# Regions cut into slots of 128 rows, and the list of expert blocks made in two parts

**Profile.** How to read it: one execution, slowest core, us unless ns; L and a number is a source line. 1 busy time by engine, 2 the same in 40 slices (tenths; PEclk the granted TensorE clock), 3 DMA queues, 4 the chain that set the end, 5 groups by cost and what they waited for, 6 DMA issues and landing times.

```text
span 570.6 us, 10145 instructions
## 1 busy us (share of the span) xinstructions
PE 439.5 (77%) x2728; PEld 373.0 (65%) x2728; DVE 260.4 (46%) x1169; ACT 189.2 (33%) x424; POOL 238.1 (42%) x336
## 2 busy tenths in 40 slices
PE   5799999999999999998200077778777677778872
PEld 5688999999999999997200055556555465557651
DVE  3345666666667666656620023343343433332341
ACT  3355455545554544552100022222222222222220
POOL 3222555555665555545620013444443433433342
PEclk9899999999999999999555557798998978875786
DMA  4340111111211111001123344455454545444440
GB/s 154 126 158 20 57 35 46 43 48 57 57 57 56 57 57 38 29 29 38 57 84 113 103 117 117 130 137 140 128 135 128 137 126 135 131 112 113 118 104 0
DMA packets 43844, 50.35 MB, mean 88 GB/s; under 512 B 6938, under 2 KB 38364, under 8 KB 43787
## 3 DMA queue, kind: packets, MB, share of 16 engines
q1 hardware_dynamic: 37806, 36.98, 24.1%
q0 software_dynamic: 5984, 12.74, 6.3%
HBM read 33.06 MB, written 18.39 MB: 90 GB/s over the span
## 4 chain that ended last, share of the span: by engine, by line
PE 54%; DMA 15%; SPq 13%; issue 8%; DVE 3%; POOL 3%; ACT 1%; POOLq 0%; DVEq 0%
PE chain_ps L804 10%; DMA out_dram<-block_out,block_rows 8%; DMA block_rows<-sorted_rows 6%; PE pair_ps L756 6%; PE pair_ps L757 5%; PE pair_ps L758 5%; PE pair_ps L784 5%; PE pair_ps L867 4%; SPq L300 3%; PE h_ps L854 3%; PE ax_ps L765 3%; SPq L332 2%; SPq L303 2%; SPq L301 2%; PE route_ps L825 2%
## 5 line engine op out<-in xcount | busy, mean ns | idle before, releaser
L432 POOL DMA_INDIRECT out_dram<-block_out,block_rows x91 | 88.8, 976 | 182.4 <-DVE block_out L622 169.3
L722 ACT ACTIVATE block_hid<-h_ps,block_up 128x128 f32<-128x128 f32 x182 | 56.8, 363 | 223.5 <-PE h_ps L854 221.5
L423 POOL DMA_INDIRECT sorted_rows<-rows,dest x64 | 62.9, 982 | 72.0 <-DVE dest L567 57.3
L617 DVE SCALAR_TENSOR_TENSOR block_sum<-pair_ps,block_rows 128x128 f32<-128x128 f32 x91 | 31.9, 351 | 112.5 <-PE pair_ps L867 112.5
L867 PE MATMUL pair_ps<-down_sb,block_hid 128*128 x364 | 76.5, 341 | 0.0
L854 PE MATMUL h_ps<-block_xt,block_up 128*128 128x128 f32 x364 | 70.5, 328 | 0.0
L804 PE MATMUL chain_ps<-w_sb,h_t 128*128 128x128 f32 x512 | 67.5, 275 | 0.0
L704 ACT ACTIVATE h_t<-pair_ps 128x512 f32<-128x512 f32 x64 | 38.2, 597 | 87.0 <-PE pair_ps L758 87.0
L804 PEld LDWEIGHTS chain_ps<-w_sb,h_t 128*128 128x128 f32 x512 | 64.7, 191 | 3.0
L867 PEld LDWEIGHTS pair_ps<-down_sb,block_hid 128*128 128x128 f32 x364 | 56.8, 223 | 13.3 <-issue 5.3
L845 PE MATMUL turn_ps<-ident,block_rows 128*128 128x128 f32 x46 | 16.8, 365 | 62.2 <-DMA block_rows<-sorted_rows 62.2
(11 more groups left out here) (130 smaller groups left out, 732.0 us busy)
## 6 DMA issues: line engine op xcount, KB each, us to landing
block_rows<-sorted_rows SPq DMA_DIRECT2D x91, 130.0 KB, 2.1
block_up<-in_pair_up SPq DMA_DIRECT2D x91, 129.0 KB, 2.1
x_sb<-in_x SPq DMA_DIRECT2D x16, 256.0 KB, 3.0
sorted_rows<-empty_rows SPq DMA_DIRECT2D x29, 130.0 KB, 1.9
down_sb<-in_pair_down SPq DMA_DIRECT2D x1, 3584.0 KB, 13.9
out_dram<-block_out,block_rows POOLq DMA_INDIRECT x91
sorted_rows<-rows,dest POOLq DMA_INDIRECT x64, 2.7
w_raw<-in_gnn_w SPq DMA_DIRECT2D x1, 512.0 KB, 5.0
```

The lines of the kernel that those rows point to most:

```text
L423: nc.gpsimd.indirect_dma_start(out=sorted_rows, out_offset=bass.IndirectOffsetOnAxis(ap=dest[group % 2][:, b:b + 1], axis=0), in_=rows[r][ ...
L432: nc.gpsimd.indirect_dma_start(out=out, out_offset=bass.IndirectOffsetOnAxis(ap=block_rows[r][:, ID_AT:ID_AT + 1].bitcast(u32), axis=0), i ...
L722: last = nc.scalar.activation(block_hid[j % 2][:, t * P:(t + 1) * P], block_hid_ps[j % 2][:, t * P:(t + 1) * P], ACT.Gelu, bias=block_up[r ...
```

**Old kernel.**

| what | value |
|---|---|
| time, median of 3 runs | 579.11 us (576.98 to 582.41) |
| the profiled execution's own time, and its span | 572.37 us, 570.6 us |
| busy: PE, DVE, ACT, POOL | 439.5, 260.4, 189.2, 238.1 us (77%, 46%, 33%, 42%) |
| chain that ended last | PE 54%, DMA 15%, SyncE's queue 13%, issue 8% |
| store of a block, `out_dram` (L432, POOL) | 91 times, mean 976 ns |
| 400 to 450 us: PE busy, granted clock, DMA share, rate | 37.31 of 50 us, 0.93, 0.49, 133 GB/s |
| a load of 128 rows (130 KB), of a pair's weights (129 KB), issue to landing | 2.1 us each (median) |

**Reference program.**

```python
def gnn(x, adj, S, W1, W2, W3):                  # called with x = layernorm(x), S = adj
    h = relu(einsum('nm,bmh->bnh', adj * S, x @ W1))      # 128 -> 256
    h = relu(einsum('nm,bmh->bnh', adj * S, h @ W2))      # 256 -> 512
    return einsum('nm,bmh->bnh', adj * S, h @ W3)         # 512 -> 128

def moe(tokens, router_w, w1, b1, w2, b2):
    probs = softmax(tokens @ router_w.T)
    rw, re = top_k(probs, 2)
    rw = rw / maximum(rw.sum(-1, keepdims=True), 1e-12)
    combine = zeros((N, 8)).at[arange(N)[:, None], re].set(rw)
    out = tokens
    for e in range(8):
        y = gelu(tokens @ w1[e] + b1[e], approximate=False) @ w2[e] + b2[e]
        out = out + combine[:, e:e + 1] * y
    return out

x = x + gnn(layernorm(x), adj, adj, W1, W2, W3)
x = x + moe(layernorm(x), router_w, w1, b1, w2, b2)
```

**Modification.** The regions are made of slots of 128 rows that lie on whole multiples of 128, 66 to a region, and a slot's number alone gives both its rows and its pair (the number divided by 66, by a multiply and a shift in the register), so a block needs one value of the list where it needed two. The list is made in two parts. The first is worked out in the last group's step, from the rows of the first 13 groups, and holds 25 slots that are full by then. The second is worked out when all groups are placed and holds the full slots that are left and each region's last, partly filled slot. The blocks of the first list begin right behind the last group's graph work, and the routing and placing of the groups 14 and 15 is worked in between the blocks 0 to 8. SyncE and TensorE read eight values of the list into registers at once, without the run-time check of their bounds. The empty rows behind the regions are written from ScalarE's queue, two at a time behind the gelu of the blocks 12 to 25, and SyncE waits for them before block 37. There are 12 buffers for rows and results instead of 6, 8 for a pair's weights, one PSUM bank instead of two for the turned block, and 92 blocks instead of 91.

```diff
...
     TOP = 2
     PAIRS = E * (E - 1) // 2
     TOKENS = GROUPS * T
-    BLOCKS = TOKENS // P + PAIRS - 1
-    STRIDE = TOKENS + P
-    NOWHERE = PAIRS * STRIDE
+    BLOCKS = TOKENS // P + PAIRS
+    SLOTS = TOKENS // P + 2
+    NOWHERE = PAIRS * SLOTS - 1
+    EARLY_GROUPS = 13
+    EARLY = EARLY_GROUPS * T // P - (PAIRS - 1)
+    LISTS = ((0, EARLY), (EARLY, BLOCKS))
+    SURE = TOKENS // P - (PAIRS - 1)
+    CLASSES = (PAIRS, 2 * PAIRS)
+    AT_ONCE = 8
...
-    BLOCK_BUFS = 6
+    BLOCK_BUFS = 12
+    UP_BUFS = 8
     ROUND = 1.5 * 2.0 ** 30
+    LIST_BEHIND = 10
+    FILL_BEHIND = 12
+    FILLS_AT_ONCE = 2
...
-        sorted_rows = nc.dram_tensor("sorted_rows", [NOWHERE + P, ROW], f32, kind="Internal").ap()
+        sorted_rows = nc.dram_tensor("sorted_rows", [(NOWHERE + 1) * P, ROW], f32, kind="Internal").ap()
+        sorted_slots = sorted_rows.rearrange("(v p) w -> v p w", p=P)
...
-        block_xt_ps = [turn_ps, ax_ps]
+        block_xt_ps = ax_ps
         block_hid_ps = h1_ps
         block_y_ps = pair_ps
-        list_ps = chain_ps
+        list_ps = [h1_ps[1], chain_ps]
...
+        def up_landed(j):
+            return (j // UP_BUFS + 1) * DONE
+
+        def list_of(j):
+            return 0 if j < EARLY else 1
+
+        def chunk_of(j):
+            low, high = LISTS[list_of(j)]
+            if (j - low) % AT_ONCE:
+                return None
+            return slice(j - low, min(j - low + AT_ONCE, high - low))
+
+        def load_slots(engine, j):
+
+            _, values = nc.values_load_multi_w_load_instructions(
+                listed[list_of(j)][0:1, chunk_of(j)], engines=[engine], min_val=0, max_val=NOWHERE,
+                skip_runtime_bounds_check_because="the smaller of NOWHERE and a sum that is not below zero")
+            return values
+
+        def pair_of(slot):
+
+            return (slot * 993) >> 16
+
+        assert all((v * 993) >> 16 == v // SLOTS for v in range(NOWHERE + 1))
...
-            def load_block(j):
-                r = j % BLOCK_BUFS
+            def load_block(j, slot):
+                r, u = j % BLOCK_BUFS, j % UP_BUFS
                 if j >= BLOCK_BUFS:
                     sp.wait_ge(block_stored[r], block_landed(j - BLOCK_BUFS))
-                first = sp.value_load(listed[0:1, 1, j:j + 1], min_val=0, max_val=NOWHERE)
                 sp.dma_start(block_rows[r][:],
-                             sorted_rows[bass.ds(first, P), :]).then_inc(block_rows_loaded[r], DONE)
-                pair = sp.value_load(listed[0:1, 0, j:j + 1], min_val=0, max_val=PAIRS - 1)
-                sp.dma_start(block_up[r][:],
-                             pair_up[bass.ds(pair, 1)].rearrange("o p h -> (o p) h")).then_inc(block_up_loaded[r], DONE)
+                             sorted_slots[bass.ds(slot, 1)].rearrange("o p w -> (o p) w")
+                             ).then_inc(block_rows_loaded[r], DONE)
+                if j >= UP_BUFS:
+                    sp.wait_ge(block_hid_ready, j - UP_BUFS + 1)
+                sp.dma_start(block_up[u][:],
+                             pair_up[bass.ds(pair_of(slot), 1)].rearrange("o p h -> (o p) h")
+                             ).then_inc(block_up_loaded[u], DONE)
...
-            sp.wait_ge(ends_known, 1)
-            for group in range(GROUPS - ROW_BUFS, GROUPS):
-                sp.wait_ge(rows_placed[group % ROW_BUFS], rows_landed(group))
-            for q in range(PAIRS):
-                end = sp.value_load(ends_int[0:1, q:q + 1], min_val=0, max_val=NOWHERE - P)
-                sp.dma_start(sorted_rows[bass.ds(end, P), :], empty_rows[:]).then_inc(ends_filled, DONE)
-            sp.wait_ge(nowhere_filled, DONE)
-            sp.wait_ge(ends_filled, PAIRS * DONE)
-            sp.wait_ge(list_ready, 1)
+            slots_at = ()
             for j in range(BLOCKS):
-                load_block(j)
+                if j == 0:
+                    sp.wait_ge(nowhere_filled, DONE)
+                    for group in range(EARLY_GROUPS - ROW_BUFS, EARLY_GROUPS):
+                        sp.wait_ge(rows_placed[group % ROW_BUFS], rows_landed(group))
+                    sp.wait_ge(list_ready, 1)
+                if j == EARLY:
+                    for group in range(GROUPS - ROW_BUFS, GROUPS):
+                        sp.wait_ge(rows_placed[group % ROW_BUFS], rows_landed(group))
+                    sp.wait_ge(list_ready, 2)
+                if j == SURE:
+                    sp.wait_ge(ends_filled, PAIRS * DONE)
+                if chunk_of(j) is not None:
+                    slots_at, chunk_at = load_slots(mybir.EngineType.SP, j), j
+                load_block(j, slots_at[j - chunk_at])
...
                 if 2 <= s:
                     place_rows(s - 2)
-            for j in range(BLOCKS):
+            second_scales(GROUPS - 1)
+            power(GROUPS - 2)
+            store_block(0)
+            residual(GROUPS - 1)
+            token_ids(GROUPS - 1)
+            store_block(1)
+            store_block(2)
+            place_rows(GROUPS - 2)
+            store_block(3)
+            store_block(4)
+            power(GROUPS - 1)
+            store_block(5)
+            place_rows(GROUPS - 1)
+            for j in range(6, BLOCKS):
                 store_block(j)
...
+            def list_slots(i):
+
 
                 def link(instruction):
-                    links[0] += 1
+                    list_links[0] += 1
                     instruction.then_inc(list_link, 1)
...
+                    dve.wait_ge(list_link, list_links[0])
+
+                n = CLASSES[i]
+                groups = (EARLY_GROUPS, GROUPS)[i]
+                dve.wait_ge(ends_moved, groups)
+                if i == 1:
+                    nc.vector.tensor_copy(ends_int[:], ends[0:1, :]).then_inc(ends_known, 1)
                 link(nc.vector.tensor_tensor(counts[:], ends[:], region[:], ALU.subtract))
...
+                link(nc.vector.tensor_scalar(rounded[:], counts[:], -(P - 1) / 2.0, ROUND, ALU.add, ALU.add))
+                link(nc.vector.tensor_scalar(full[:], rounded[:], -ROUND, 1.0 / P, ALU.add, ALU.mult))
+                if i == 0:
+                    nc.vector.tensor_copy(slots[0][:], full[:])
+                    nc.vector.tensor_scalar(begin[0][:], region[:], 1.0 / P, None, ALU.mult)
+                    link(nc.vector.tensor_copy(sums[0][:, PAD:PAD + n], full[:]))
+                else:
+                    nc.vector.tensor_tensor(slots[1][:, 0:PAIRS], full[:], listed_full[:], ALU.subtract)
+                    nc.vector.scalar_tensor_tensor(begin[1][:, 0:PAIRS], region[:], 1.0 / P, listed_full[:],
+                                                   ALU.mult, ALU.add)
+                    link(nc.vector.scalar_tensor_tensor(begin[1][:, PAIRS:], region[:], 1.0 / P, full[:],
+                                                        ALU.mult, ALU.add))
+                    link(nc.vector.tensor_copy(sums[0][:, PAD:PAD + n], slots[1][:]))
+                now, reach = 0, 1
+                while reach < n:
+                    link(nc.vector.tensor_tensor(sums[1 - now][:, PAD:PAD + n], sums[now][:, PAD:PAD + n],
+                                                 sums[now][:, PAD - reach:PAD + n - reach], ALU.add))
+                    now, reach = 1 - now, reach * 2
+                upto = sums[now][:, PAD:PAD + n]
+                nc.vector.tensor_tensor(first[i][:, 0:n], begin[i][:], slots[i][:], ALU.add)
+                link(nc.vector.tensor_scalar(passed[i][:], upto, block_at[:], None, ALU.is_le))
+                link(nc.vector.tensor_reduce(found[i][:], passed[i][:], axis=AX, op=ALU.add))
+                nc.vector.tensor_tensor(first[i][:, 0:n], first[i][:, 0:n], upto, ALU.subtract)
+                link(nc.vector.tensor_scalar(is_class[i][:], class_ids[:, 0:n + 1], found[i][:], None, ALU.is_equal))
+                link(nc.vector.tensor_tensor(class_first[i][:], is_class[i][:], first[i][:], ALU.mult))
+                link(nc.vector.tensor_reduce(own_first[i][:], class_first[i][:], axis=AX, op=ALU.add))
+                nc.vector.tensor_scalar(listing[i][:], own_first[i][:], block_at[:], float(NOWHERE),
+                                        ALU.add, ALU.min).then_inc(listing_done, 1)
+                if i == 0:
+                    link(nc.vector.tensor_tensor(listed_full[:], full[:], upto, ALU.subtract))
+                    link(nc.vector.tensor_scalar(listed_full[:], listed_full[:], float(EARLY), 0.0, ALU.add, ALU.max))
+                    link(nc.vector.tensor_tensor(listed_full[:], listed_full[:], full[:], ALU.min))
+
+            def list_out(i):
+                dve.wait_ge(listing_turned, i + 1)
+                nc.vector.tensor_copy(listed[i][:], list_ps[i][0:1, 0:P]).then_inc(list_ready, 1)
...
+                if s == GROUPS - 1:
+                    list_slots(0)
...
+                if s == GROUPS - 1:
+                    list_out(0)
...
-            list_blocks()
+            add_graph(GROUPS - 1)
             block_turn_out(0)
```

(197 more changed lines are left out.)

30 lines of the change are left out of this document (14 added, 16 removed).

**Forecast.** SyncE's register reads were taken to pace the old loop; without them, close TensorE, GpSimd and DMA limits. 272 + 161 + 8 = 441 us of span, so 446 us forecast, range 424 to 478.

**Effect.** The kernel now needs 23.2% less time.

The changed kernel takes 443.85 us (median of 4 runs, 443.07 to 445.85) where the kernel before took 578.05 beside it: a ratio of 0.768, 95% interval 0.762 to 0.773. The span of the profiled execution is 441.3 us.

The account below looks back on a forecast made before the run.

Parts of the forecast that it names:

- a start at 272 us: Expert-block loop starts at 272 us instead of 329, on a list ready by then, with fills and last routing hidden.
- 92 blocks at 1.75: Expert-block loop without the old reads: an estimated 1.75 us to a block, 92 x 1.75 = 161 us.
- 8 us for filling and draining: Expert-block loop: 8 us added to the span for filling and draining.
- 3 us had been put down for it: VectorE's last step before the blocks: making the first list there was allowed 3 us.
- the register reads on SyncE's queue: Old block loop: SyncE's queue sets the pace, 2.23 us to a block with two register reads and two issues.
- three limits of 1.25 to 1.4: Block loop without reads: TensorE 1.40 us, GpSimd's scatters about 1.3, DMA 1.25 to a block, hindering each other.
- Hiding the last routing behind blocks: Start of the block loop: last routing goes behind blocks, part of starting at 272 us instead of 329.

**Why the prediction was right in its sum, and wrong in what makes it.**

The kernel takes 443.85 us where 446 was forecast, and the span is 441.3 us where 441 was worked out. The terms of that sum (a start at 272 us, 92 blocks at 1.75, 8 us for filling and draining) fared unequally, and that they came to the right number is in part luck.

**The start, right.** The forecast let the expert blocks begin at 272 us instead of 329, because the 28 fills leave the path and the first list is ready by then. The first block is turned at 272.70 us. The last graph matmul is some 3 us later than before; 2.0 of them TensorE waits for VectorE, which works out the list in its last step. 3 us had been put down for it. Not all of the 57 us is kept: with two checked reads to a block and 6 buffers put back, block 32 begins 42.6 us earlier than in the kernel before (372.20 us against 414.78), with the last routing and the fills now among the first 32 blocks.

**What made the loop faster: half a cause.** The forecast named the register reads on SyncE's queue as what sets the pace (2.23 us to a block before, 1.08 after) and had all the gain of the loop follow from their going. This step failed. With the new reads and only 6 buffers the kernel takes 517.3 us, with 12 and 8 buffers and the old reads 506.6, with neither 533.8, with both 443.9 (on another chip; on the two chips the kernel before differs by 6 us). So two limits stood side by side at nearly the same height: SyncE's queue at 2.28 us to a block (with the old reads and 12 buffers it waits 1.5 us in 179, so it is busy without a pause), and the round trip of a buffer at about 2.3 (with the new reads and 6 buffers SyncE waits for stores 92.8 us in 186; load 2 to 3 us, turn, down, weigh, store 3 to 4 us, 8 to 10 us in all, in which 6 buffers carry only 4 blocks, since TensorE turns each block two ahead of the one it finishes). Taking either away leaves the other: 17 us for the reads alone, 27 for the buffers alone, 90 for the two. That is the main cause of the measured outcome, together with the start, which is worth the other 38 us (571.8 us before, 533.8 with both limits put back, on one chip). The profile before had held both: the chain of waits around 400 to 440 us goes now through SyncE's reads and issues, with 42% of it (L300 to L304), and now through the store of a block, with 22%:

```profile
by line: DMA out_dram<-block_out,block_rows 21.9%; issue 18.0%; DMA block_rows<-sorted_rows 12.3%; SPq L300 12.2%; SPq L303 10.7%; SPq L301 9.6%; SPq L304 9.2%; PE pair_ps L867 4.6%; PE h_ps L854 3.3%; PE ax_ps L845 1.9%; DVE block_sum L617
```

The forecast read the one and put the deeper buffers of the diff at nothing.

**The clock belongs to it.** In the kernels that keep one of the two limits, TensorE waits for the rows of about every second block, and the granted clock over 77 blocks is 0.83 (old reads) and 0.81 (6 buffers); in the changed kernel it is 1.00, and the same matmuls are busy 110 us instead of 147 and 146. At half clock a block takes TensorE 2.54 us, more than either limit, so that blocks which run there are slow on their own account. The chain of waits of the changed kernel shows two of them in a row:

```profile
306.24 1.15 PE pair_ps L988 x4
...
308.78 1.14 PE pair_ps L988 x4
```

What the clock adds was not isolated by a run, and so the 90 us are those of the two limits together with what they cost in clock.

**The pace of 1.75 us to a block, near the mean, and that by luck.** From the first block's down matmul to the last block's the pace is 1.67 us, which makes the 92 blocks 7 us shorter than forecast, and filling and draining take 15 us instead of 8: two errors that cancel. No stretch ran at that mean: the blocks 0 to 11 took 2.9 us each, the next 77 took 1.49, most of them exactly TensorE's 1.41. The forecast had spread three limits of 1.25 to 1.4 that get in each other's way over the whole loop. GpSimd's stores and the DMA engines did not hold the late blocks back: TensorE had almost the whole chain of waits, with DMA at a share of 0.79. Only beside the fills, at a DMA share of 0.97 from 330 to 350 us, did they: the 17 blocks 15 to 31 took 28.7 us, 4.7 more than at 1.41. Of these, 1.4 belong to block 15, where ScalarE's issuing of the fills held TensorE up.

**Hiding the last routing behind blocks: nearly nothing.** The forecast counted on it. With all routing and the second list worked out before the first block, the kernel took 447.4 us, its span 445.4, 4 us more, though its loop began 18.5 us later. What was in between the blocks was paid for there: VectorE works out the second list for 4.9 us while TensorE waits 3.4 of them, blocks stand behind ranks and places, and the clock is at 0.51 from 290 to 310 us. So hardly any of the gain at the start comes from routing and blocks side by side. What is left is that the 28 fills, 30.6 us in front of the loop before, no longer stand there, and that loads are under way early; this is argued, as no run puts the fills back.

**Eight registers to a read: nothing.** One value to a read, without the check of its bounds, took 442.0 us. On SyncE's queue a load of one value takes 0.28 us and a block then 1.37 us, under TensorE's 1.41. What counted is that one read does for two and that the check is gone, the two together: no run separates them.

**What to carry to other kernels.**

When a loop is fed by a queue, work out two paces, that of the issuing queue and that of a buffer's round trip, the second as the round trip's time over the buffers less those that the consumer holds ahead. Where the chain of waits changes back and forth between the two, they are about equal, and one of them alone gives little: here 17 and 27 us, against 90 for both. And ask of work that is moved in between other work whether the engine that both need, here VectorE, has the room: moved work that stops TensorE can cost it the clock as well, here 0.51 from 290 to 310 us.

**What the runs showed that was not expected.**

A store's landing grows with the load: over the whole kernel its median was 2.3 us with 6 buffers and 3.3 us in the changed kernel, and beside the fills the chain of waits of the changed kernel holds the last two steps below (the first two lines are the issues of stores with 6 buffers and in the changed kernel, with the median us to landing):

```profile
out_dram<-block_out,block_rows POOLq DMA_INDIRECT x92, 2.3
...
out_dram<-block_out,block_rows POOLq DMA_INDIRECT x92, 3.3
...
324.33 7.68 DMA out_dram<-block_out,block_rows
332.17 6.15 DMA block_rows<-sorted_rows
```

The Trainium skill ("DMA: Bandwidth & Descriptors", Issuing engines are not separate DMA queues) says that DMAs issued from several engines still share the same 16 DMA engines and that only issue time is saved. The share of 0.97 at 302 GB/s from 330 to 350 us, with fills from ScalarE's queue beside SyncE's loads, agrees. With 12 buffers these 14 us of load and store cost the loop little: the blocks 16 to 31 took 3.3 us more than at 1.41 each.
